# Query square sums moved between the first three products' sums

**Trace summary.** How to read it: one execution, slowest core, us unless ns; L and a number is a source line. 1 busy time by engine, 2 the same in 40 slices (tenths; PEclk the granted TensorE clock), 3 DMA queues, 4 the chain that set the end, 5 groups by cost and what they waited for, 6 DMA issues and landing times.

```text
span 910.8 us, 18392 instructions
## 1 busy us (share of the span) xinstructions
PE 767.4 (84%) x6152; PEld 466.5 (51%) x6152; DVE 690.1 (76%) x2046; ACT 628.8 (69%) x970; POOL 628.8 (69%) x414
## 2 busy tenths in 40 slices
PE   3968555578997699288778989999999999999997
PEld 1344121234443367122234757777777777777775
DVE  7859999965875687598999878676766666666654
ACT  3855233314455587168779988898988888889895
POOL 4008999711677556466988997787868686868695
PEclk9989899999999899699999999999999999999999
DMA  5899400018100210432600000000000000000000
GB/s 150 118 120 190 138 0 0 18 31 232 34 13 7 55 54 22 136 107 55 187 1 1 1 3 1 13 0 12 0 12 0 12 0 12 0 0 12 0 13 14
DMA packets 52793, 40.48 MB, mean 44 GB/s; under 512 B 6059, under 2 KB 44734, under 8 KB 52734
## 3 DMA queue, kind: packets, MB, share of 16 engines
q1 hardware_dynamic: 49662, 37.28, 18.7%
q0 software_dynamic: 3072, 2.51, 1.0%
HBM read 18.07 MB, written 14.88 MB: 36 GB/s over the span
## 4 chain that ended last, share of the span: by engine, by line
PE 26%; POOL 24%; DVE 22%; issue 16%; ACT 7%; DMA 4%; SPq 1%; DVEq 0%; POOLq 0%; ACTq 0%
PE PS L1914 24%; POOL scratch L748 21%; DVE scratch L1378 4%; DVE PS L1369 2%; DMA A<-A 2%; DVE scratch L1675 2%; DVE resid L1577 2%; DVE stats L1412 1%; DVE scratch L1683 1%; PE PS L1921 1%; POOL resid L734 1%; POOL disp L658 1%; ACT scratch L1202 1%; ACT scratch L1198 1%; DVE resid L1425 1%
## 5 line engine op out<-in xcount | busy, mean ns | idle before, releaser
L748 POOL TENSOR_TENSOR scratch<-scratch 128x1024 f16<-128x1024 f32 x128 | 272.9, 2134 | 84.5 <-ACT scratch L1202 82.3
L1862 DVE SCALAR_TENSOR_TENSOR resid<-PS,coef,resid 128x128 f32<-128x128 f32 x512 | 144.1, 344 | 108.6 <-PE PS L1914 102.8
L1914 PEld LDWEIGHTS PS<-A,scratch 128*128 128x128 f16 x3456 | 203.4, 98 | 37.8 <-POOL scratch L748 4.8
L1914 PE MATMUL PS<-A,scratch 128*128 128x128 f16 x3456 | 217.1, 219 | 3.9 <-POOL scratch L748 1.6
L1914 PE MATMUL PS<-A 128*128 (+1 forms) x768 | 186.8, 379 | 0.7 <-DVE A L1706 0.2
L1198 ACT ACTIVATE scratch<-PS,cols 128x512 f32<-128x512 f32 x256 | 163.8, 683 | 25.8 <-PE PS L1914 18.9
L1202 ACT ACTIVATE scratch<-scratch 128x1024 f16<-128x1024 f32 x128 | 135.3, 1057 | 5.0
L617 POOL TENSOR_TENSOR scratch<-A 128x1024 f32<-128x1024 f32 x32 | 75.9, 2393 | 64.2 <-DVE A L1349 56.6
L1914 PE MATMUL PS<-scratch,ident 128*128 128x512 f32 x160 | 81.2, 625 | 44.5 <-DVE scratch L1378 44.3
L1914 PEld LDWEIGHTS PS<-A 128*128 128x128 f16 x768 | 70.7, 98 | 66.5 <-issue 0.7
L658 POOL DMA_INDIRECT disp<-A,scratch x64 | 62.9, 982 | 36.6 <-issue 30.2
(11 more groups left out here) (337 smaller groups left out, 1332.7 us busy)
## 6 DMA issues: line engine op xcount, KB each, us to landing
A<-A SPq DMA_DIRECT2D x22, 256.0 KB, 7.2
y_rows<-zeros SPq DMA_DIRECT2D x8, 512.0 KB, 6.1
A<-y_rows SPq DMA_DIRECT2D x14, 256.0 KB, 3.9
disp<-zeros SPq DMA_DIRECT2D x4, 528.0 KB, 21.4
resid<-in_L_attn_x SPq DMA_DIRECT2D x8, 256.0 KB, 4.1
A<-scratch SPq DMA_DIRECT2D x8, 256.0 KB, 6.8
A<-in_L_ffn_ew SPq DMA_DIRECT2D x1, 2048.0 KB, 12.4
A<-scratch SPq DMA_DIRECT2D x32, 64.0 KB, 2.0
```

The lines of the kernel that those rows point to most:

```text
L748: pool.tensor_tensor(h_low[n % 4], h_full[n % 2], h_high[n % 4], SUB).then_inc(S("m1_low"), 1)
L1862: last = STT(out=resid[:, g, :], in0=bank(4 + e % 2)[:, t * C:(t + 1) * C], scalar=coef[b % 2][:, t, e:e + 1], in1=resid[:, g, :], op0=MUL ...
L1914: return nc.tensor.matmul(o, l, r, start=start, stop=stop)
```

**Old kernel.**

- median of 3 runs: 912.53 us (912.03 to 913.47)
- profiled execution, its own time: 912.53 us
- its span: 910.8 us
- mean granted TensorE clock: 0.973
- busy: PE, DVE, ACT, POOL: 84%, 76%, 69%, 69%

**Task.**

```python
B, S, HID, NH = (8, 512, 128, 16); D = HID // NH      # D = 8
q = _l2norm((x @ Wq).reshape(b, s, nh, d))            # a / max(sqrt(sum(a*a)), 1e-12)
k = _l2norm((x @ Wk).reshape(b, s, nh, d))
v = (x @ Wv).reshape(b, s, nh, d)
beta = jax.nn.sigmoid(x @ Wbeta)
def step(state, inp):
    kk = kt[..., :, None] * kt[..., None, :]
    state = state * (1.0 - bb * kk) + bb * (vt[..., :, None] * kt[..., None, :])
    out_t = jnp.einsum('bhij,bhj->bhi', state, qt)
    return (state, out_t)
```

**Change tried.** The eight square sums are no longer issued ahead of all product sums. Rows 0 to 2 follow the sum of product 0, rows 3 to 5 that of product 1, rows 6 and 7 that of product 2. The wait for the last scaled keys, which stood before them, is dropped; product 0 comes later than those keys on VectorE.

```diff
-            pe.wait_ge(S("bk_ready"), at(HALF - 1))
-            square_sums(range(D))
             for i in range(D):
                 for p in range(HALF):
                     n = i * HALF + p
...
                         last = mm(bank(6 + i % 2), ident[:, :], p_ring[n % 2][:, u, :],
                                   start=p == 0 and u == 0, stop=p == HALF - 1 and u == 1)
                     last.then_inc(S("r0_acc"), 1)
+                    if n < 3:
+                        square_sums(range(3 * n, min(3 * n + 3, D)))
```

**Estimate beforehand.** The prediction took VectorE to set the pace in layer 0's attention stage, with late square sums delaying its maximum by 5.2 us and that loss staying; nothing else added. It forecast 917.6 us, range 915.0 to 919.3.

**Effect.** The edit cost 0.72% of the run time.

The changed kernel took 919.59 us (median of 8 runs) beside 913.62 us for the kernel before in 8 runs on the same chip: ratio 1.0072, 95% interval 1.0052 to 1.0091, slower by 4.8 to 8.3 us. Its profiled execution took 920.64 us, its span is 918.9 us, its mean granted TensorE clock 0.953. In each comparison here the kernel before is that of the same job. One of the 8 runs took 1981.77 us; it counts in the median (919.26 without it), while the ratios and their intervals leave such executions out and so are not the quotients of the medians.

What follows compares the result with a forecast made beforehand.

Steps and rivals of the forecast that it cites:

- Starting the first sum sooner brings nothing: Attention stage, layer 0: product 0's sum starts about 1.5 us sooner, at some 86.8 instead of 88.39; nobody waited for it.
- The rival: Attention stage: if read 2 really hung on the sums, starting them 1.5 us sooner gives 911.0 us; chance of faster 0.03.
- The length of TensorE's stretch: TensorE, product 0 to last square sum: 28 records from 86.8 take 14.3 us, ending about 101.1; maximum 5.2 us late.
- some 3.4 us for a wholly fast TensorE: Same TensorE stretch, run wholly at the fast pace despite about 10 us rest before it: loss some 3.4 us.
- No query product waits for its sum: VectorE's query products in the attention stage: each waits only for a product two steps back, so sum timing costs nothing.
- ScalarE's decays behind the root are ready in time: ScalarE, next decays held behind the root: ready by about 103.2, before VectorE's reciprocal ends, so no added loss.
- VectorE is full afterwards, so the 5.2 us stays.: VectorE after the maximum, reciprocal and scan 5: no idle time to recover the slip, so the whole 5.2 us remains.

**Why the prediction was right in its cause and too small in its size.**

**Where the time went.** Shown: the query square sums, issued between the first three products' sums, ended at about 101.3 us of the span instead of about 88.4. ScalarE's root and VectorE's maximum, which make the query's norm from them, stand at fixed places in their engines' programs and waited for them, VectorE for 5.33 us. VectorE is the full engine of this stage, and the lag of 5.37 us was unchanged 80 us later, at the last scan. The kernel took 919.59 us beside 913.62, ratio 1.0072 (1.0052 to 1.0091), and in another job 920.44 beside 913.44. With TensorE's work left in its old order and only the signal given later, VectorE waited 1.83 us there and the kernel took 915.64 us beside 913.44. With the changed order and TensorE kept busy ahead of it, VectorE waited 3.04 us and the kernel took 917.86 us beside 913.44. Wait and loss go together in all three. In a fourth run, with the changed order on TensorE, root and maximum were taken later in their programs: the wait was gone, and the kernel still took 917.14 us beside 913.44. That was more than the 0.5 to 2 us expected, and its trace shows other waits in its place, two of them (0.41 and 0.86 us) on product sums that came behind square sums. So the wait at the maximum is what the change costs as it stands, but taking that wait away does not give all of it back.

**Starting the first sum sooner brings nothing.** Right: it started 1.9 us sooner (86.49 against 88.39 us; 0.3 of it because the first scan of this execution was that much sooner), and nothing came of it: VectorE was full in the kernel before and reads a sum only two products later. The rival, that the chain of waits names TensorE ahead of the query products and so an earlier sum would give 911.0 us, is out: the kernel took 919.59. The releasers in that chain are inferred; the timeline shows VectorE starting each product up to number 2 as the scan before it ended, in both kernels.

**The length of TensorE's stretch.** This was the step that was mis-sized: 14.3 us were forecast from product 0 to the last square sum, taken from the old stretch of 24 records plus four fast ones. From 86.49 to the root's start at 101.33 it was 14.84 us, and 15.27 us in the second profile of the changed kernel: 0.5 and 1.0 us too little. The old stretch was taken after a rest of 3.4 us, the new one comes after 10.0 us, and its first six records or so ran at the slower of the two clock levels: the granted clock was 0.50 from 86 to 90 us, and product 0's sum took 3.78 us instead of 1.98. With TensorE kept busy before it, the stretch from 86.48 to 98.80 us took 12.32, and VectorE's wait fell from 5.33 to 3.04 us. The forecast had put the loss at some 3.4 us for a wholly fast TensorE; the stage grew by 3.14. The Trainium skill, "TensorE: Matmul & The Clock Gate", section "What's actually happening", says that the array runs at 1.2 GHz after idling and at 2.4 GHz once it is busy; the trace agrees, with the loads of these records 0.85 us apart at first and 0.43 later.

**No query product waits for its sum.** Missed in one place: VectorE's query product number n needs the sum of product n - 2, and three square rows now stand before product 1's sum, so product 3 on VectorE started 0.2 us late in one profile and 0.55 us in the other. It added nothing to the loss: the maximum behind it waited for the root anyway, and the later product only shortened that wait. With root and maximum taken later, such waits counted: 0.41 and 0.86 us at products 3 and 4.

**ScalarE's decays behind the root are ready in time.** Right: the two for VectorE's scan 5 ended near 103.0 us, and the reciprocal ended at 106.0. GpSimd, which the forecast left out, waits for the square sums too; it came to that place 2.7 us after their end and lost nothing.

**"VectorE is full afterwards, so the 5.2 us stays."** The lag stayed, but 0.54 us came on top at the last output row, which waited 2.62 instead of 2.08 us for TensorE's last sum; the granted clock from 190 to 210 us was 0.90 instead of 1.00. This recurred in all four profiles with the changed order on TensorE (waits of 2.51 to 2.62 us, clock 0.90 or 0.91) and in none of the three with the old order (2.08 us, clock 1.00), so it seems to go with the order, though it comes some 95 us behind the edit; why the clock falls there is not shown. The profiled rows thus give 5.66 us (first to last scan) plus 0.54, 6.2 us, where 5.2 were forecast; the second profile of the changed kernel gives 6.09 plus 0.53, 6.6 us.

**The forecast time.** 917.6 us, with a range to 919.3; the median was 919.59, 2.0 us more. About 1.1 us of that is the base: the forecast stood on 912.53 us (with 5.2 that is 917.7, not 917.6), while the same kernel beside the changed one measured 913.62. The other 0.9 us are of the size of the two misses in the sum: 0.5 us or more on TensorE's stretch, and the 0.54 us at the last row, which the forecast put at nothing.

**Left open.** In the first pair of profiles the lag grew by another 2.4 us between 430 and 520 us, at falls of TensorE's clock; the two profiles of the kernel before show none there, all five of kernels with a later or rearranged stage do (by 1.1 to 2.4 us). But the kernel before's own timed runs reach from 912.53 us at a mean clock of 0.972 to 915.91 at 0.955, and its two profiled executions (912.53 and 912.33 us) lie 0.9 and 1.1 us below the median of 913.44. The medians of the changed kernel are 6.0 and 7.0 us above the kernel before, where the stage and its last row account for 6.2 and 6.6; in the other three runs it is 3.7 us against 3.7 (root and maximum later), 2.2 against 1.9 (late signal) and 4.4 against 3.7 (TensorE kept busy). That leaves under 1 us for the far stretch in each. Whether any of it belongs to the change was not settled.

**What to carry to other kernels.**

Before work is pushed back on an engine that has time, look at who reads its result and where that reader stands in its own program: the maximum starts 0.6 us after the sums' end when it waits for them, so by the rows of the kernel before the sums could have ended at 96.0 instead of 88.4 us before anyone waited (an estimate: 7.6 us of slack). They slipped by 12.9 us, the 5.3 us beyond the slack became VectorE's wait, and everything behind it in VectorE's program came as much later. Price a stretch on TensorE by rows that follow a rest as long as the one the change makes. When the reader is moved instead, count what its new place costs: that order traded a wait of 5.33 us for 1.9 us of smaller waits and a maximum that took 0.86 us longer.

**What the runs showed of the hardware.**

The same maximum (128x512 float32) took 0.43 us in SBUF with GpSimd idle (the keys' maximum, at 63.09 us of the kernel before), 0.68 to 0.70 us in PSUM with GpSimd busy, and 1.54 us in SBUF when it started in the middle of a GpSimd operation (rows of the run with root and maximum later):

```profile
106.02 1.54 DVE L1337 TENSOR_SCALAR nr<-nr 128x512 f32<-128x512 f32 x1
107.59 3.35 DVE L1338 RECIPROCAL nr<-nr 128x512 f32<-128x512 f32 x1
```

```profile
104.92 2.35 POOL L608 TENSOR_TENSOR A<-A 128x1024 f32<-128x1024 f32 x1
107.23 4.83 POOL L617 TENSOR_TENSOR scratch<-A 128x1024 f32<-128x1024 f32 x2
```

The maximum started at 106.02 and ended at 107.56, 0.3 us after GpSimd's operation from 104.92. The Trainium skill, "SBUF — State Buffer", its table of terms, says that VectorE and GpSimd share a port pair that one holds for a whole instruction while the other waits; the maximum's rows fit that, though no run here isolated it. Not every instruction of VectorE is held so: the reciprocal behind it, in SBUF too and beside a GpSimd operation, took 3.35 us, as the one on PSUM operands did (3.36).

GpSimd turned out nearly as full as VectorE: it worked without a gap from 86 to 120 us in the kernel before, and with VectorE's 4 us of maximum and reciprocal taken later, the scan that follows there waited 0.65 us for it. And in the changed kernel thirty-four matmuls ahead of the first sum, whose results nobody reads, bought back 2.3 us of wait: 917.86 us where the changed kernel alone took 920.44 in the same job.
